# A gated delta-rule decoder layer: the second sequence's tokens in reversed quarters, wide merges in pairs

### Which function is being tuned?

```python
qkvz = x @ W_qkvz ; b_gate, a = split(x @ W_ba)
q, k, v = silu(causal_conv4(q, k, v))          # a window of four tokens
beta = sigmoid(b_gate) ; g = -exp(A_log) * softplus(a + dt_bias)
q, k = l2norm(q) * K**-0.5, l2norm(k)
for t in range(T):                             # gated delta rule, per head
    S = S * exp(g_t)
    S = S + outer(k_t, (v_t - k_t @ S) * beta_t)
    o_t = q_t @ S
attn = rmsnorm(o * silu(z)) * (1 + norm_weight) @ W_out
x = layernorm(x + attn)
x = layernorm(x + masked_softmax(x @ ctx.T / sqrt(D)) @ ctx)
x = layernorm(x + quantised_feed_forward(x))
```

### What was edited?

The tokens of the second sequence (odd units) lie on partitions with their four quarters of 32 in reversed order (3, 2, 1, 0); free axes keep the order of time, except in the Silu outputs of keys and values, which are written reversed, and where the keys are the moving side, which are read reversed. A unit's triangle of the second sequence is thus mirrored on the partitions, and the 32 and 64 wide products of one unit of each sequence stand on disjoint partitions and columns of TensorE and are issued next to each other, with results in one column range. X32 and X64 halve in columns. The copies into U, the transposes, the cut of own blocks and the Silus of keys and values are done once for each sequence. GpSimd's `eyes` holds both the identity and its quarter-reversed form.

```diff
         self.bank = [top.enter_context(nc.psum_tensor(f"bank{i}", [P, 512], F32)) for i in range(8)]
-        self.ident = sb("ident", [P, P])
+        self.eyes = sb("eyes", [P, d.NB, P])
+        self.ident = self.eyes[:, 0, :]
...
-    bank, ident = m.bank, m.ident
+    bank, ident, eyes = m.bank, m.ident, m.eyes
...
-        X32 = sb("X32", [P, HB, Q])
-        X64 = sb("X64", [P, HB, 2 * Q])
+        X32 = sb("X32", [P, G, Q])
+        X64 = sb("X64", [P, G, 2 * Q])
...
         def units(mat, n, at=0):
+        def pairs(mat, n):
+            return mat[:, 0:G * n].rearrange("p (g n) -> p g n", n=n)
+        def of_seq(mat, b):
+            return mat.rearrange("p (g b) t -> p b g t", b=NB)[:, b]
+        def in_rows(cols, b):
+            return cols if b == 0 else cols.rearrange("p (q t) -> p q t", t=Q)[:, ::-1, :]
+        def quarter(q):
+            return slice(q * Q, (q + 1) * Q)
+        STEP32 = ((0, 0, 1), (0, 2, 3), (1, 3, 2), (1, 1, 0))
+        TOP, LOW = slice(0, 2 * Q), slice(2 * Q, T)
+        STEP64 = ((0, TOP, LOW), (1, LOW, TOP))
+        def token_cols(q, b):
+            return quarter(q if b == 0 else NQ - 1 - q)
+        def at_col(q):
+            return q % 2 * Q
         def out_bank(c, n):
...
         def _(pool):
-            pool.memset(ident[:], 0.0).then_inc(consts, 1)
+            pool.memset(eyes[:], 0.0).then_inc(consts, 1)
...
+            pool.tensor_copy(eyes[:, 1, :].rearrange("p (q t) -> p q t", t=Q), in_rows(ident[:], 1)).then_inc(consts, 1)
...
-                pool.tensor_tensor(diag[:], ident[:].rearrange("p (a t) -> p a t", a=1).to_broadcast([P, HB, T]),
-                                   beta[:, a.it].rearrange("p h i b -> p (h i b)").rearrange("p (a t) -> p a t", t=1)
-                                   .to_broadcast([P, HB, T]), ALU.mult).then_inc(diag_done, 1)
+                pool.wait_ge(consts, 3)
+                pool.tensor_tensor(diag[:].rearrange("p (g b) t -> p g b t", b=NB),
+                                   eyes[:].rearrange("p (a b) t -> p a b t", a=1).to_broadcast([P, G, NB, T]),
+                                   beta[:, a.it].rearrange("p h i (b t) -> p (h i) b t", t=1)
+                                   .to_broadcast([P, G, NB, T]), ALU.mult).then_inc(diag_done, 1)
             def scale_w_out(b):
...
                 for q in range(NQ):
-                    rows = slice(q * Q, (q + 1) * Q)
-                    last = pool.tensor_tensor(own[rows].rearrange("p h n t -> p h (n t)"), AT[f.par][rows, :, rows],
-                                              half_of[rows].rearrange("p (a n) t -> p a (n t)", a=1).to_broadcast([Q, HB, Q]), ALU.mult)
-                    last.then_inc(own_done, 1)
-                pool.wait_ge(own_done, NQ * (f.it + 1))
+                    rows = quarter(q)
+                    for seq in range(NB):
+                        pool.tensor_tensor(of_seq(own[rows].rearrange("p h n t -> p h (n t)"), seq),
+                                           of_seq(AT[f.par][rows, :, token_cols(q, seq)], seq),
+                                           half_of[rows].rearrange("p (a n) t -> p a (n t)", a=1).to_broadcast([Q, G, Q]),
+                                           ALU.mult).then_inc(own_done, 1)
+                pool.wait_ge(own_done, NQ * NB * (f.it + 1))
...
                 for kb in range(G):
-                    last = nc.tensor.matmul(bank[2 + i][:, cols], mixed[:, 0, cols], mixed[:, i, cols], start=True, stop=True)
+                    last = nc.tensor.matmul(bank[2 + i][:, cols], mixed[:, 0, cols], in_rows(mixed[:, 0, cols], kb % NB) if i == 0 else mixed[:, i, cols],
+                                            start=True, stop=True)
             def spread_decays():
...
                 for i in range(HB):
                     for q in range(NQ):
-                        last = nc.tensor.matmul(x_bank(b)[rows, i * BASE:(i + 1) * BASE], AT[b.par][rows, i, rows], T16[rows, i, 0:BASE],
+                        last = nc.tensor.matmul(x_bank(b)[rows, i * BASE:(i + 1) * BASE], AT[b.par][rows, i, token_cols(q, i % NB)], T16[rows, i, 0:BASE],
...
             def x32(b):
-                for i in range(HB):
-                    for q in (0, 2):
-                        rows, low = slice(q * Q, (q + 1) * Q), slice((q + 1) * Q, (q + 2) * Q)
-                        last = nc.tensor.matmul(x_bank(b)[low, i * Q:(i + 1) * Q], AT[b.par][rows, i, low], T64[rows, i, 0:Q],
-                                                start=True, stop=True)
+                for g in range(G):
+                    for seq, q, l in STEP32:
+                        rows, low, i = quarter(q), quarter(l), g * NB + seq
+                        last = nc.tensor.matmul(x_bank(b)[low, g * Q:(g + 1) * Q], AT[b.par][rows, i, token_cols(l, seq)],
+                                                T64[rows, i, at_col(q):at_col(q) + Q], start=True, stop=True)
             def merge32(b):
...
-                for i in range(HB):
-                    for q in (0, 2):
-                        rows, low = slice(q * Q, (q + 1) * Q), slice((q + 1) * Q, (q + 2) * Q)
-                        last = nc.tensor.matmul(bank[7][rows, i * Q:(i + 1) * Q], X32[low, i, :], U[b.par][low, i, low],
+                for g in range(G):
+                    for seq, q, l in STEP32:
+                        rows, low, i = quarter(q), quarter(l), g * NB + seq
+                        last = nc.tensor.matmul(bank[7][rows, g * Q:(g + 1) * Q], X32[low, g, :], U[b.par][low, i, low],
-            TOP, LOW = slice(0, 2 * Q), slice(2 * Q, T)
             def x64(b):
-                for i in range(HB):
-                    last = nc.tensor.matmul(x_bank(b)[LOW, i * 2 * Q:(i + 1) * 2 * Q], AT[b.par][TOP, i, LOW], T64[TOP, i, :],
-                                            start=True, stop=True)
+                for g in range(G):
+                    i, out = g * NB, x_bank(b)[:, g * 2 * Q:(g + 1) * 2 * Q]
+                    nc.tensor.matmul(out[LOW], AT[b.par][TOP, i, LOW], T64[TOP, i, :], start=True, stop=True)
+                    for q in range(2):
+                        last = nc.tensor.matmul(out[quarter(q)], AT[b.par][LOW, i + 1, token_cols(q, 1)], T64[LOW, i + 1, :],
+                                                start=True, stop=True)
             def merge64(b):
-                for i in range(HB):
-                    last = nc.tensor.matmul(bank[7][TOP, i * 2 * Q:(i + 1) * 2 * Q], X64[LOW, i, :], U[b.par][LOW, i, LOW],
-                                            start=True, stop=True)
+                for g in range(G):
+                    for seq, rows, low in STEP64:
+                        last = nc.tensor.matmul(bank[7][rows, g * 2 * Q:(g + 1) * 2 * Q], X64[low, g, :], U[b.par][low, g * NB + seq, low],
+                                                start=True, stop=True)
             def solve(b):
...
             for b in range(NB):
-                for k in range(DC):
-                    last = nc.tensor.matmul(bank[2][:, b * HV:(b + 1) * HV], xT[:, k, b * T:(b + 1) * T],
-                                            wba[:, k, 0:HV], start=(k == 0), stop=(k == DC - 1))
+                for q in range(1 if b == 0 else NQ):
+                    rows, cols = (slice(0, P), slice(0, T)) if b == 0 else (quarter(NQ - 1 - q), slice(T + q * Q, T + (q + 1) * Q))
+                    for k in range(DC):
+                        last = nc.tensor.matmul(bank[2][rows, b * HV:(b + 1) * HV], xT[:, k, cols], wba[:, k, 0:HV],
+                                                start=(k == 0), stop=(k == DC - 1))
...
-                nc.scalar.activation(mixed[:, j, :], conv[:, j, :], ACT.Silu).then_inc(silu_done, 1)
+                if j == 1:
+                    nc.scalar.activation(mixed[:, j, :], conv[:, j, :], ACT.Silu).then_inc(silu_done, 1)
+                    return
+                to, src = (w[:, j, :].rearrange("p (i b t) -> p b i t", i=KH, b=NB) for w in (mixed, conv))
+                nc.scalar.activation(to[:, 0], src[:, 0], ACT.Silu)
+                to, src = (w[:, 1].rearrange("p i (q t) -> p i q t", t=Q) for w in (to, src))
+                nc.scalar.activation(to[:, :, ::-1, :], src, ACT.Silu).then_inc(silu_done, 1)
             def gate(f, n):
...
             def set_u32(b):
-                for q in (0, 2):
-                    rows, low = slice(q * Q, (q + 1) * Q), slice((q + 1) * Q, (q + 2) * Q)
-                    last = nc.scalar.activation(U[b.par][rows, :, low], units(bank[7][rows], Q), ACT.Copy)
+                for seq, q, l in STEP32:
+                    last = nc.scalar.activation(of_seq(U[b.par][quarter(q), :, quarter(l)], seq), pairs(bank[7][quarter(q)], Q), ACT.Copy)
             def set_u64(b):
-                nc.scalar.activation(U[b.par][0:2 * Q, :, 2 * Q:T], units(bank[7][0:2 * Q], 2 * Q), ACT.Copy).then_inc(u2_set, 1)
+                for seq, rows, low in STEP64:
```

(20 more changed lines are left out.)

### What does the profiler show before the change?

One profiled execution on the slowest core, in us unless ns is written; L12 is line 12 of the kernel. 1 busy time (PEld: TensorE's weight loads), 2 busy tenths in 40 slices (PEclk: granted clock), 3 DMA queues, 4 the chain that ended last, 5 costly groups with the idle time before them and its releaser, 6 DMA issues. The chain is left out here.

```text
span 310.3 us, 8561 instructions; the slowest of 8 cores (303.2 to 310.3 us)
## 1 busy us (share of the span) xinstructions
PE 278.1 (90%) x3112; PEld 225.6 (73%) x3112; DVE 228.6 (74%) x805; ACT 185.7 (60%) x519; POOL 174.4 (56%) x372
## 2 busy tenths in 40 slices
PE   7895887699999999999997999999998598998882
PEld 6685676488768777886895788778866497887761
DVE  0379678766997898889789968997898338524783
ACT  1441393846776675779578756966774418363533
POOL 7036771878297858776875978487857750000000
PEclk9798899959999999999999999999999959999999
DMA  6358004700354073308404430621001000000001
GB/s 151 111 109 224 13 1 115 229 2 0 89 186 162 3 216 107 113 12 265 159 4 111 165 108 0 210 90 47 2 0 55 16 4 3 0 0 2 0 2 34
DMA packets 20137, 24.20 MB, mean 78 GB/s; under 512 B 1696, under 2 KB 15680, under 8 KB 20096
## 3 DMA queue, kind: packets, MB, share of 16 engines
q1 hardware_dynamic: 19504, 23.47, 25.2%
q10 hardware_dynamic: 592, 0.20, 0.3%
HBM read 23.36 MB, written 0.29 MB: 76 GB/s over the span
## 5 line engine op out<-in xcount | busy, mean ns | idle before, releaser
L1045 DVE SCALAR_TENSOR_TENSOR conv<-bank,taps_w,conv 128x254 f32<-128x254 f32 (+2 forms) x192 | 76.8, 469 | 8.2 <-ACT conv L811 8.0
L469 PE MATMUL bank<-xT,w_in 128*128 128x256 f32 x256 | 66.0, 405 | 3.3 <-issue 1.6
L469 PEld LDWEIGHTS bank<-xT,w_in 128*128 128x128 f32 x256 | 49.2, 202 | 11.4 <-issue 4.5
L408 POOL TENSOR_TENSOR inv<-inv,prod 128x120 f32<-128x120 f32 (+14 forms) x120 | 46.1, 384 | 9.4
L384 POOL TENSOR_TENSOR own<-AT,half_of 32x256 f32<-32x256 f32 x32 | 28.7, 897 | 38.0 <-DVE AT L1090 29.4
L405 POOL TENSOR_TENSOR prod<-rowb,inv 128x120 f32<-128x120 f32 (+14 forms) x120 | 38.4, 320 | 16.8 <-DVE rowb L1108 0.2
L811 ACT ACTIVATE conv<-bank,taps_w 128x256 f32<-128x256 f32 x62 | 25.8, 467 | 19.1 <-PE bank L469 19.1
L654 PE MATMUL bank<-wo,xgT 128*128 128x256 f32 x128 | 30.2, 386 | 2.1 <-ACT xgT L879 2.1
L474 PE MATMUL bank<-w_in,xT 128*128 128x512 f32 x64 | 30.2, 594 | 0.0
L654 PEld LDWEIGHTS bank<-wo,xgT 128*128 128x128 f32 x128 | 23.5, 190 | 6.7 <-ACT xgT L879 3.8
L824 ACT ACTIVATE mixed<-conv 128x512 f32<-128x512 f32 x32 | 20.0, 626 | 9.0 <-DVE conv L1045 9.0
(11 more groups left out here) (201 smaller groups left out, 548.1 us busy)
## 6 DMA issues: line engine op xcount, KB each, us to landing
w_in<-L_attn_W_qkvz SPq DMA_DIRECT2D x16, 512.0 KB, 7.6
w_in<-L_attn_W_qkvz SPq DMA_DIRECT2D x16, 256.0 KB, 5.3
wo<-L_attn_W_out SPq DMA_DIRECT2D x8, 512.0 KB, 4.0
egb<-eg_scratch SPq DMA_DIRECT2D x14, 256.0 KB, 7.9
w2s<-L_ffn_w SPq DMA_DIRECT2D x1, 704.0 KB, 6.4
w1s<-L_ffn_w SPq DMA_DIRECT2D x1, 640.0 KB, 4.8
w3s<-L_ffn_w SPq DMA_DIRECT2D x1, 640.0 KB, 4.9
x_sb<-x SPq DMA_DIRECT2D x1, 256.0 KB, 3.1
```

The costliest lines, as they stand in the source:

```text
L408: pool.tensor_tensor(inv[:, :, r + 1:BASE], inv[:, :, r + 1:BASE], pr, ALU.subtract).then_inc(inv_step, 1)
L469: last = nc.tensor.matmul(bank[j % 2][:, i * TOK:(i + 1) * TOK], w_in[f.par][:, k, tile_of(j, i), :], xT[:, k, :], start=(k == 0), stop=(k ...
L1045: dve.scalar_tensor_tensor(out=z[:, seqs, s:T], in0=y[:, seqs, 0:T - s], scalar=taps_w[:, TAPS - 1 - s, ch:ch + 1], in1=z[:, seqs, s:T], o ...
```

### How long did it take before?

| | |
|---|---|
| median of 3 runs | 310.98 us (310.76 to 311.06) |
| profiled execution, its own time | 312.01 us |
| its span, slowest core | 310.3 us (cores 303.2 to 310.3) |
| busy: TensorE (PE), VectorE (DVE), ScalarE (ACT), GpSimd (POOL) | 278.1, 228.6, 185.7, 174.4 us |
| TensorE busy in the stretch 120 to 150 us | 29.26 of 30 us at full granted clock |
| merge32 on TensorE (32 instructions), its ScalarE copy into U | 0.69 us, 0.76 us |
| X32 and X64 copies on VectorE, one each | 415 ns, 695 ns |
| Silu of one group, `mixed<-conv` 128x512, on ScalarE | 625 ns |
| POOL's wait for AT before own, 60 to 250 us | 22.7 us in 6 waits |
| VectorE's wait for V, 60 to 250 us | once, 4.60 us, in the last round |
| TensorE's wait for the transpose of V, per round | 0.76 us in most rounds |
| the round's period at its transpose of V | (221.86 - 79.17) / 5 = 28.5 us |

### What did the forecast say?

It took GpSimd's loop to V, closing last without slack, to bound: six rounds +4, the last +1, first microseconds +0.5, last step's merges back about 1.3, sum +4: 315 us, between 309.5 and 319; chance of slower 0.73.

### Did it help?

Run time went up by 2.0%.

The changed kernel takes 317.33 us (316.12 to 318.28, 4 runs) against 310.87 us of before: a ratio of 1.0201, with a 95% interval of 1.016 to 1.0243. It is slower by 6.5 us. In some executions the cores of one die ran longer at a lower clock; the ratios leave these out, the medians do not.

A forecast was written before the change was run, and what follows sets the result against it.

The forecast's parts named there:

- Two loops close together and GpSimd's has no slack, although TensorE is the busiest: In the rounds, V ends at 163.84 us and xg at 163.90; GpSimd's chain from own to V runs without a pause.
- The cut grows by 0.95 us a round: GpSimd's own, eight operations of 32x128 for four of 32x256: 5.0 us for 4.05, on the loop that closes last.
- X64 for the second sequence is split by quarters, "so I count nothing there": TensorE's x64 must be split by quarters for the second sequence; no gain or loss was counted.
- Merge64 gains 0.5 us, x32 and merge32 0.3 each: TensorE's products in pairs: merge64's 1.14 us falls by about 0.5, x32 and merge32 by about 0.3 each.
- Six rounds of about 0.65 us, and 1 us in the last round: Slack of up to 1 us in some rounds leaves about 0.65: six rounds give +4, the last one +1.
- The split Silus and the second identity cost 0.5 us in the first microseconds: At the kernel's start, the split Silus and second identity were to add 0.5 us.
- The last step's merges give back 1.3 us: In the last step, merges with nothing between them were to give back about 1.3 us.
- The rival named in the prediction: TensorE's loop binds, GpSimd's wait takes up the cut; eight rounds save 0.7 to 1.1 us each; near 304 us; faster 0.20.

### Why was the prediction right in its direction and range, and wrong in its main cause?

The main cause of the loss is x64 (TensorE's x product of the last merge, from 64 to 128), not GpSimd's cut of the diagonal blocks out of AT (own). The change issues x64 as one 64x64 product of the first sequence and then two 64x32 products of the second; products of unlike shape do not overlap, each change of shape costs time, and x64 takes 2.02 us a round for 1.14. With all of x64 in 64x32 products it takes 0.66 us and the kernel 311.94 us instead of 317.33. In the kernel before, x64 of every second unit alone cut in two 64x32 products brought 319.45 us for 309.54.

The cut, from four operations into eight, comes second. In the middle rounds it and x64 cost the same time side by side, each being enough to lengthen them from 28.4 to 28.9 us: with x64 short and the cut in eight they still take 28.8. The loss outside them, in the second round and in the last step's merges, goes with x64. What the cut costs once x64 is short is 0.7 us between slowest cores and 2.4 us between the means of the cores (308.4 and 306.0 us), or 3.8 between slowest cores where x64 was made short as 64x64 products; the runs do not settle it further.

- *Two loops close together and GpSimd's has no slack, although TensorE is the busiest.* Right. One loop runs through the cut and GpSimd's inversion to its result V, the other through TensorE's products to xg, VectorE's product with the read-out; VectorE's next transpose of V waits for both. In the kernel before, the cut in eight alone made the round 28.35 to 28.87 us and the kernel 1.5% slower (1.0151).
- *The cut grows by 0.95 us a round.* Mis-sized: 4.04 to 4.55 us, 0.51. The price of one operation was right, 559 ns for about 570; the 55 ns reckoned between two of them had no row behind it, and the eight leave (4.55 - 8 * 0.559) / 7 = 0.011 us.
- *X64 for the second sequence is split by quarters, "so I count nothing there".* This is the step that failed. It grew by 0.88 us in every middle round, in TensorE's loop, which was tied with GpSimd's. With the cut alone put back the changed kernel took 317.59 us, no less than before that repair, since xg's loop held its rounds at 28.95 us. With x64 of the second sequence as one product alone, V's loop held them at 28.8. Only with both repaired did most rounds go back to about 28.4, and the time was 311.21 us, that of before (ratio 1.0023, 0.9982 to 1.0064).
- *Merge64 gains 0.5 us, x32 and merge32 0.3 each.* About right: 1.14 to 0.68 us, and 0.69 to 0.45 each. The rounds do not show it: ScalarE's copies into U after merge32 grew from 0.76 to 1.11 us, and x64 took back more than merge64 gave.
- *Six rounds of about 0.65 us, and 1 us in the last round.* Near for the middle rounds, 0.56 each, though x64 alone would have cost as much; too high for the last, 0.5 us.
- *The split Silus and the second identity cost 0.5 us in the first microseconds.* Not seen: the first transpose of V starts at 45.5 us on the mean of the cores, for 46.4.
- *The last step's merges give back 1.3 us.* Wrong in sign: the mean over the cores went from 21.4 to 22.9 us. Nothing stands between these merges to hide x64's 0.88 us, and ScalarE's copies of weights ahead of the copy into U hide merge32's gain. On cores with the same granted clock in this stretch, 0.92, they take 21.1 to 21.7 us before and 22.2 to 22.8 after; the rest of the 1.5 us goes with the clock, which was 1.00 on two cores before and on none after. With x64 in products of one shape they take 21.6 us.
- *The second round* had no term of its own, and lost 1.2 us on the mean of the cores and 2.2 between the slowest cores of the two profiles (31.58 to 33.77). TensorE waits there for X32 before merge32, and runs below its full clock. The timeline of the slowest core before and after:

```profile
61.98 0.69 PE L585 MATMUL bank<-U,X 32*32 32x32 f32 x32 [2.14 <-DVE X L1143]
```

```profile
59.43 0.65 PE L621 MATMUL bank<-U,X 32*32 32x32 f32 x32 [4.09 <-DVE X L1192]
60.01 3.78 PE L504 MATMUL bank<-xT,w_in 128*128 128x256 f32 x8
```

  The eight instructions that take 1.99 us at 2.4 GHz in later rounds take 3.78 here, at 1.2 GHz, and the x64 that follows 3.09 us. The window 60 to 80 us, first the slowest core before, then after (busy of PE, PEld, DVE, ACT, POOL; granted clock; DMA share; GB/s):

```profile
60.00:80.00 20.00, 18.02 (x136) 14.70 (x140) 14.43 (x51) 11.92 (x33) 15.54 (x38) 0.83 0.04 15
```

```profile
60.00:80.00 20.00, 20.00 (x130) 15.03 (x127) 12.23 (x27) 10.96 (x37) 12.22 (x34) 0.71 0.00 1
```

  Over the cores the granted clock of this window is 0.89 on the mean before and 0.85 after, from 0.70 to 1.00. It goes with x64: in the one profiled execution of each kernel, the three with x64 in mixed shapes (the changed one, that with the cut put back, and that of before with x64 split) have seven cores of 24 between 0.69 and 0.72, and the five others have none of 40 under 0.77. The slowest core sets the time, so this part counts in full, but it scatters.

The predicted range, 309.5 to 319 us around 315, held the measured 317.33 us, but partly by luck, because errors met: the cut was taken at twice its size and the first microseconds at a loss that did not come, while x64 was taken at nothing and the last step's merges at a gain. The rival named in the prediction, TensorE's loop binding and 304 us, had the binding half right: it was TensorE's loop that first held most rounds once the cut was put back. It was longer, and not shorter.

### What carries over to other kernels?

In this kernel products on disjoint parts of the array overlapped only where they were cut in the same shape. Where one operand forces a narrower cut on one of a pair, cut its partner just as narrow, even at twice the instructions. When two loops end within 0.1 us of each other, price the change in both of them and test repairs together as well as singly: here each repair alone left the rounds as long as they were, and the cut's repair alone looked worthless. A split made for the sake of a layout is to be counted on every engine that has to follow it.

### What did the runs show of the hardware?

Thirty-two 64x32 instructions in one shape took 0.66 us, sixteen 64x64 in pairs 0.68, and twenty-four in alternating shapes 2.02. That is 84 ns an instruction for alternating shapes and 21 for one shape of 64x32. Alternating costs time even where every product reads the same 64 partitions and no pairs are lost: with x64 of every second unit cut in two in the kernel before, it took 2.02 us for 1.14.

A GpSimd operation that meets VectorE's scan lasts until the scan ends. After the change, slowest core:

```profile
161.97 2.33 POOL L440 TENSOR_TENSOR prod<-rowb,inv 128x16 f32<-128x16 f32 x1
162.00 2.28 DVE L1101 TENSOR_TENSOR_SCAN W<-egb,diag 128x1024 f32<-128x1024 f32 x1
164.38 0.22 POOL L443 TENSOR_TENSOR inv<-inv,prod 128x16 f32<-128x16 f32 x1
```

The product of 128x16 takes 2.33 us beside the scan, and the operation of the same size behind it 0.22. Its start is recorded 0.03 us ahead of the scan's; in another kernel's round the operation starts 0.17 us behind it (157.66 and 157.49 us in the kernel before, on core 2) and ends with it as well. Apart from that order this agrees with the Trainium skill, SBUF — State Buffer, Summary: rules for kernel authors, by which the later of a GpSimd operation that reads SBUF and a VectorE one with two SBUF inputs blocks until the first finishes. It takes about 1.9 us out of nearly every round of V's loop, in all kernels alike; no run here moved the scan.
